# A two-layer transformer on eight cores: an order of work for each engine, PSUM banks in one pool, context transposed in HBM, and one selector matmul for each stack

**Profile.** How to read it: one execution, slowest core, us unless ns; L and a number is a source line. 1 busy time by engine, 2 the same in 40 slices (tenths; PEclk the granted TensorE clock), 3 DMA queues, 4 the chain that set the end, 5 groups by cost and what they waited for, 6 DMA issues and landing times.

```text
span 468.1 us, 9248 instructions; the slowest of 8 cores (455.2 to 468.1 us)
## 1 busy us (share of the span) xinstructions
PE 422.4 (90%) x3309; PEld 343.0 (73%) x3309; DVE 342.1 (73%) x758; ACT 266.2 (57%) x544; POOL 129.6 (28%) x138
## 2 busy tenths in 40 slices
PE   2889969988879999979999999999999989979995
PEld 1867959865557766659988788887887756669884
DVE  0679888998699896897773777787778866545354
ACT  8424623695247666537564586874567546437580
POOL 2251503022332010142235530015252000165670
PEclk9999997999988999999999999999999979999999
DMA  8778567466443410041886766716432620024651
GB/s 178 171 229 226 167 166 235 142 185 157 145 143 106 109 38 24 2 146 54 236 243 200 194 197 197 198 43 180 120 114 47 172 60 1 1 68 122 188 183 39
DMA packets 32902, 63.47 MB, mean 136 GB/s; under 512 B 4205, under 2 KB 4205, under 8 KB 32859
## 3 DMA queue, kind: packets, MB, share of 16 engines
q1 hardware_dynamic: 32859, 62.90, 47.6%
HBM read 54.74 MB, written 3.53 MB: 124 GB/s over the span
## 4 chain that ended last, share of the span: by engine, by line
PE 61%; DVE 16%; DMA 8%; ACT 5%; POOL 3%; issue 3%; SPq 2%; DVEq 0%; ACTq 0%
PE wk L68 10%; PE wk L70 9%; PE wk L69 9%; PE ps_s L805 5%; PE ps_o L825 4%; DMA sb_craw<-ctxw 4%; PE ps_o L828 4%; PE wk L775 3%; PE wk L710 3%; DVE sb_mx L1004 2%; DMA sb_kstc<-kflat 2%; DMA kflat<-sb_srck 2%; DVE sb_xm L1025 2%; PE ps_s L68 2%; PE ps_o L69 2%
## 5 line engine op out<-in xcount | busy, mean ns | idle before, releaser
L1229 POOL TENSOR_TENSOR sb_w_lo_parts<-sb_raw,sb_w_hi_parts 128x512 fp32r<-128x512 f32 x63 | 85.3, 1366 | 138.2 <-ACT sb_w_hi_parts L1089 138.0
L1173 ACT ACTIVATE sb_pt<-ps_s 125x448 f32<-125x448 f32 (+1 forms) x128 | 63.4, 542 | 36.5 <-PE ps_s L805 34.7
L1089 ACT ACTIVATE sb_w_hi_parts<-sb_raw 128x512 fp32r<-128x512 f32 x112 | 67.1, 628 | 25.9 <-DMA sb_raw<-main 21.2
L1004 DVE TENSOR_REDUCE sb_mx<-wk 112x1 f32<-112x376 f32 x128 | 61.5, 542 | 11.5 <-PE wk L775 11.1
L805 PE MATMUL ps_s<-sb_qst,sb_kstc 98*125 98x224 f32 (+1 forms) x256 | 46.9, 294 | 3.8 <-ACT sb_pt L1173 3.1
L805 PEld LDWEIGHTS ps_s<-sb_qst,sb_kstc 98*125 98x125 f32 (+1 forms) x256 | 36.4, 189 | 15.3 <-issue 5.9
L883 DVE TENSOR_TENSOR sb_w_lo_parts<-sb_raw,sb_w_hi_parts 128x512 fp32r<-128x512 f32 x49 | 37.2, 776 | 7.0 <-ACT sb_w_hi_parts L1089 6.2
L775 PE MATMUL wk<-sb_kstc,sb_qst 96*112 96x376 f32 x128 | 37.8, 384 | 4.5 <-DMA sb_kstc<-kflat 1.7
L878 DVE CUSTOM_DVE_ANT_0 sb_raw<-sb_raw,sb_cond_row 128x512 f32<-128x512 f32 x48 | 35.9, 778 | 5.5 <-DMA sb_raw<-main 5.5
L1047 DVE TENSOR_TENSOR sb_qst<-sb_xm,sb_qst 128x224 fp32r<-128x224 f32 x32 | 19.0, 592 | 27.7 <-ACT sb_qst L1194 27.4
L828 PE MATMUL ps_o<-sb_pt,sb_ones 125*32 125x224 f32 (+1 forms) x512 | 36.8, 360 | 0.0
(11 more groups left out here) (146 smaller groups left out, 1090.9 us busy)
## 6 DMA issues: line engine op xcount, KB each, us to landing
sb_raw<-main SPq DMA_DIRECT2D x160, 256.0 KB, 3.4
sb_kstc<-sb_srck SPq DMA_DIRECT2D x48, 93.8 KB, 2.2
sb_kstc<-kflat SPq DMA_DIRECT2D x12, 375.0 KB, 5.4
sb_craw<-ctxw SPq DMA_DIRECT2D x16, 256.0 KB, 4.4
kflat<-sb_srck SPq DMA_DIRECT2D x4, 750.0 KB, 7.0
sb_row_bias<-rows SPq DMA_DIRECT2D x4, 224.0 KB, 4.3
sb_ctx_raw<-ctx SPq DMA_DIRECT2D x1, 672.0 KB, 10.3
sb_ctx_raw<-ctx SPq DMA_DIRECT2D x1, 448.0 KB, 7.8
```

The lines of the kernel that those rows point to most:

```text
L1004: dve.tensor_reduce(mx2[:, u // 4, u // 2 % 2, u % 2:u % 2 + 1], wk[0:TP, b, 0:HALF], AX.X, ALU.max).then_inc(s.max_free, 1)
L1089: act.activation(split_chunk(c)[0], raw[:, i % RAW, :], ACT.Copy).then_inc(s.w_hi, 1)
L1173: act.activation(probs(p, g, c)[:, j, :, :], ps_s[0:kp, nth[e] % 2, 0:2 * N].rearrange("p (a n) -> p a n", a=2), ACT.Exp, scale=SCALE).the ...
L1229: pool.tensor_tensor(lo, raw[:, i % RAW, :], f32(hi), ALU.subtract).then_inc(s.w_lo_pool, 1)
```

**Old kernel.**

| | us |
|---|---|
| time, median of 3 (lowest to highest) | 469.68 (466.11 to 482.77) |
| span of the profiled execution, slowest core | 468.1 (cores 455.2 to 468.1) |
| TensorE busy in it | 422.4 (90%) |
| VectorE busy | 342.1 (73%) |
| ScalarE busy | 266.2 (57%) |
| GpSimd busy | 129.6 (28%) |
| chain that ended last, by engine | TensorE 61%, VectorE 16%, DMA 8%, ScalarE 5%, GpSimd 3%, issue 3% |

**Computes.**

```python
# x (8, 224, 512), cond (8, 512), ctx (8, 750, 512), float32; 16 heads of 32
# layer 0, with e = cond; layer 1, with c = silu(cond) and context = layernorm(ctx)
xn = _adaln(x, noise_emb, ln1_w, ln1_b)          # norm, * (1 + gamma(e)) + beta(e)
q, k, v = jnp.split(xn @ qkv_w.T, 3, axis=-1)
q = _rope(q.reshape(B, L, N_HEADS, HEAD_DIM))
k = _rope(k.reshape(B, L, N_HEADS, HEAD_DIM))
x = x + _attn(q, k, v) @ sa_out_w.T              # 224 keys
xn = _adaln(x, noise_emb, ln2_w, ln2_b)
q = _rope((xn @ q_w.T).reshape(B, L, N_HEADS, HEAD_DIM))
...                                              # 750 keys: rope(context @ k_w.T), context @ v_w.T
x = x + _attn(q, k, v) @ ca_out_w.T
xn = _adaln(x, noise_emb, ln3_w, ln3_b)
x = x + (_gelu(xn @ ffn_w1.T + ffn_b1) @ ffn_w2.T + ffn_b2)   # 2048 hidden
```

**Patch.**

- Each engine has its own order of events (601 for VectorE, 591 for TensorE, 470 for ScalarE, 259 for the DMA queue, 105 for GpSimd) in place of the common one, and a table names the bank of every use of PSUM. All eight banks are one pool.
- Low parts are written over the raw chunk in its slot: 11 slots of raw and low parts with 8 of high parts, 7 and 5 for context weights. GpSimd makes 76 of 112 weight chunks' low parts (63 before) and 11 of 16 context chunks' (7 before). The low parts of keys and of attention outputs, 15 of 32 of them VectorE's before, are now all VectorE's.
- Context of layer 0 is loaded already transposed, in six parts, and its rows again later for layer 1. `cond`, the row biases, `x` and the context rows are laid out in HBM with 128 partitions, and no DMA broadcasts over partitions.
- The high part of a projection goes to half of the partitions of a tile and the low part to the other half, so that one selector matmul builds what two built, and 96 of 192 are left.
- Rotary products, attention outputs and gelu are kept in PSUM in place, and biases are added while splitting. gelu's second pass waits for its first.
- The maximum is kept as its negative, in one tensor of 53 words a head, by reductions of a few columns.
- The 61 filler matmuls of 512 columns go. There are 35 of 448 columns in TensorE's order (letter z), and six of 32x32 by 448 ahead of the context value projections of layer 0.
- TensorE leaves out a wait for a count that an earlier wait of its own had reached.

The core of the diff ("..." marks what is left out):

```diff
-RAW, SLOTS = 5, 7
-CRAW, CSLOTS = 2, 5
+LO_SLOTS, HI_SLOTS = 11, 8
+CLO_SLOTS, CHI_SLOTS = 7, 5
...
-WORK_BANKS, Y_BANKS = 4, (2, 3)
-BUSY = {("k", 0, 0, "K", 1): 7, ("k", 0, 0, "Q", 0): 4, ("k", 0, 0, "Q", 1): 3, ("f", 0, 2, "K"): 2, ("t", 0, 0, 0): 7,
-        ("x", 1, 0): 10, ("f", 1, 0, "Q"): 6, ("t", 1, 0, 0): 2, ("x", 4, 0): 4, ("x", 5, 0): 10, ("u", 5, 0): 6}
+BANKS = 8
+ORDER = dict(
+    SP="""
+CCXXXXTXXTCCxCCckwwwwwwwwLwCwwwLLLLLLLLLLLwwwwwwCwwLLLwwLLLLLLLLwLwwZRwwwwbwwwwwwwwwwwwwCLCLZRwwCwwwwwwwLCLCCLLwCwwwwwwwwwwwwwwwwwwwwwwwwwwwwwwwwwwwww
...
+        self.events = {}
+        for engine, per in kinds.items():
+            left = {LETTERS[engine][kind]: iter(es) for kind, es in per.items()}
+            self.events[engine] = [next(left[letter]) for letter in "".join(ORDER[engine].split())]
+        self.banks, self.held_by, last = {}, {}, {}
+        free = iter(int(b) for b in "".join(BANK_TABLE.split()))
+        for e in self.events["PE"]:
+            self.banks[e] = [next(free) for _ in range(banks_of(e))]
+            self.held_by[e] = [last.get(b) for b in self.banks[e]]
+            for i, b in enumerate(self.banks[e]):
+                last[b] = (e, i)
...
-        raw = sb("raw", [P, RAW, CHUNK])
-        w_hi, w_lo = sb("w_hi_parts", [P, SLOTS, CHUNK], F32R), sb("w_lo_parts", [P, SLOTS, CHUNK], F32R)
-        craw = sb("craw", [P, CRAW, CHUNK])
-        cw_hi, cw_lo = sb("cw_hi_parts", [P, CSLOTS, CHUNK], F32R), sb("cw_lo_parts", [P, CSLOTS, CHUNK], F32R)
-        wk = psum("wk", [P, WORK_BANKS, 512])
-        ps_s = psum("ps_s", [P, 2, 512])
-        ps_o_all = psum("ps_o", [P, 2, 512])
-        ps_o, ps_sum = ps_o_all[:, 0, 0:N], ps_o_all[:, 1, 0:N]
-        ps_u = [ps_s[:, 0, 0:N], ps_s[:, 1, 0:N], ps_o, ps_sum]
-        ps_y = wk[:, Y_BANKS[0]:Y_BANKS[0] + TT]
+        raw_at = nc.sbuf_base
+        w_lo, cw_lo = sb("w_lo_parts", [P, LO_SLOTS, CHUNK], F32R), sb("cw_lo_parts", [P, CLO_SLOTS, CHUNK], F32R)
+        raw_all = nc.alloc_sbuf_tensor_at("sb_raw", [P, LO_SLOTS + CLO_SLOTS, CHUNK], F32, offset=raw_at)
+        w_hi, cw_hi = sb("w_hi_parts", [P, HI_SLOTS, CHUNK], F32R), sb("cw_hi_parts", [P, CHI_SLOTS, CHUNK], F32R)
+        ps = ctx.enter_context(nc.psum_tensor("ps", [P, BANKS, 512], F32))
...
-            def load_ctx(n, part, done):
-                tiles = slice(*CTX_LOADS[n]) if n is not None else slice(0, CT)
-                sp.dma_start(ctx_raw[part, tiles, :], io["ctx"].rearrange("(t p) d -> p t d", p=CP)[part, tiles, :]).then_inc(done, 16)
+                if kind == "cx":
+                    i = e[1]
+                    sp.dma_start(ctx_raw[:, i, 0:KT * CP], io["ctxt"][:, i, :]).then_inc(s.ctx_in[i], 16)
+                elif kind == "cr":
+                    if e[1] == 0:
+                        sp.wait_ge(s.ctx_lo, at(("cxl", 0, CT - 1)))
+                    tiles = slice(*ROW_LOADS[e[1]])
+                    sp.dma_start(ctx_raw[:, tiles, :], io["ctx"][:, tiles, :]).then_inc(s.rows_in[e[1]], 16)
+                elif kind == "cl":
+                    i = e[1]
+                    if i >= CLO_SLOTS:
...
-            def keep_busy(e):
-                for _ in range(BUSY.get(e, 0)):
-                    pe.matmul(ps_s[:, 0, :], selector[:, 0:P], selector[:, 0:512], start=True, stop=True)
+            def need(signal, count):
+                if reached.get(signal.name, 0) < count:
+                    pe.wait_ge(signal, count)
+                    reached[signal.name] = count
+            def claim(e, i=0):
+                for free in bank_free(e, i):
+                    need(*free)
+                return bank(e, i)
+            def pause(e, to):
+                if narrow(e):
+                    need(s.act_const, PICKS)
+                for _ in range(narrow(e)):
+                    pe.matmul(to[0:HD, 0:2 * 7 * HD], selector[0:HD, 0:HD], selector[0:HD, :], start=True, stop=True)
+                elif kind == "z":
+                    need(s.act_const, PICKS)
+                    pe.matmul(claim(e)[:, 0:2 * 7 * HD], selector[:, 0:P], selector[:], start=True, stop=True)
...
-                        j = 2 * pair + jj
-                        for part in range(2):
-                            c0 = (7 * j + SEL[kd, ("hi", "lo")[part]]) * HD
-                            mm = pe.matmul(to[0:STACK, jj * N:(jj + 1) * N], selector[:, c0:c0 + STACK], src[:, unit(e), part, :],
-                                           start=(part == 0), stop=(part == 1))
+                        c0 = (7 * jj + SEL[kd, pair]) * HD
+                        mm = pe.matmul(to[0:STACK, jj * N:(jj + 1) * N], selector[:, c0:c0 + STACK], src[:, unit(p, g, kd), pair, :],
+                                       start=True, stop=True)
...
-                    dve.tensor_tensor(fa[:, n_, :], b, cos[:, 0:N], ALU.mult).then_inc(s.f_cos, 1)
-                    one = ago(e, 1)
-                    if one:
-                        dve.wait_ge(s.f_flat, at("f_flat", one))
-                    dve.stream_shuffle(fs[:], b, SWAP).then_inc(s.f_shuf, 1)
-                    dve.wait_ge(s.f_shuf, at("f_shuf", e))
-                    dve.tensor_tensor(fs[:], fs[:], sin[:, 0:N], ALU.mult).then_inc(s.f_sin, 1)
-                    dve.wait_ge(s.f_sin, at("f_sin", e))
-                    dve.tensor_tensor(fa[:, n_, :], fa[:, n_, :], fs[:], ALU.add).then_inc(s.f_flat, 1)
-                elif kind == "h":
-                    dve.wait_ge(s.f_hi, at("f_hi", e))
+                    dve.tensor_tensor(fs[:, n_, :], b, sin[:, 0:N], ALU.mult).then_inc(s.f_sin, 1)
+                    dve.wait_ge(s.f_sin, at(e))
+                    dve.tensor_tensor(b, b, cos[:, 0:N], ALU.mult).then_inc(s.f_cos, 1)
...
+                    dve.tensor_tensor(b, b, fs2[:, n_, :], ALU.add).then_inc(s.f_flat, 1)
+                elif kind == "fl":
+                    _, p, g, kd = e
+                    b, n_ = bank(("f", p, g, kd))[:, 0:N], unit(p, g, kd)
+                    for pair in range(2):
+                        here, other = SIDES[pair], SIDES[1 - pair]
+                        hi, lo = src[here, n_, pair, :], src[other, n_, pair, :]
+                        dve.wait_ge(s.f_hi, at(("fh", p, g, kd), 2, pair))
+                        if p < 3:
+                            dve.tensor_tensor(lo, b[here], f32(hi), ALU.subtract).then_inc(s.f_lo, 1)
+                        else:
+                            dve.scalar_tensor_tensor(lo, b[here], col(f"b{kd}{p}", g)[here], f32(hi), ALU.add, ALU.subtract).then_inc(s.f_lo, 1)
...
-                        dve.tensor_copy(mhl[:, hs, :, STACK], mx[:, hs, :]).then_inc(s.m_top, 1)
-                        dve.wait_ge(s.m_top, at("m_top", e))
-                        dve.tensor_tensor(mhl[:, hs, :, STACK + 1], mx[:, hs, :], mhl[:, hs, :, STACK], ALU.subtract).then_inc(s.m_ready, 1)
+                    dve.tensor_reduce(halves[:, hs, :, TOP], shift[:, hs, :, of], AX.X, ALU.max, negate=True).then_inc(s.m_top, 1)
+                        dve.tensor_reduce(halves[:, hs, :, LOW], shift[:, hs, :, TOP // 2:MAX + 1:MAX - TOP // 2], AX.X, ALU.add, negate=True).then_inc(s.m_ready, 1)
...
-                    act.activation(hf[:, f % 2, :], ps_u[f % 4], (ACT.Gelu, ACT.Gelu_apprx_tanh)[p // 3], bias=col(f"b1_{p // 3}", f)).then_inc(s.g_flat, 1)
-                    if f >= HS:
-                        act.wait_ge(s.dn_done, at("dn_done", ("dn", p, f - HS)))
-                    act.activation(hh[:, f % HS, :], ps_u[f % 4], (ACT.Gelu, ACT.Gelu_apprx_tanh)[p // 3], bias=col(f"b1_{p // 3}", f)).then_inc(s.g_hi, 1)
+                    act.activation(hh[:, f % HS, :], b, (ACT.Gelu, ACT.Gelu_apprx_tanh)[p // 3], bias=col(f"b1_{p // 3}", f)).then_inc(s.g_hi, 1)
+                    act.wait_ge(s.g_hi, at(e))
+                    act.activation(b, b, (ACT.Gelu, ACT.Gelu_apprx_tanh)[p // 3], bias=col(f"b1_{p // 3}", f)).then_inc(s.g_flat, 1)
...
-    own = [dict(x=a["x"][c], ctx=a["ctx_1024"][c], cond=a["cond_1024"][c])
+def transposed(ctx):
+    return np.ascontiguousarray(ctx.T.reshape(KT, P, CT, CP).transpose(1, 2, 0, 3).reshape(P, CT, KT * CP))
+    own = [dict(x=by_partitions(a["x"][c], TP), ctx=by_partitions(a["ctx_1024"][c], CP), ctxt=transposed(a["ctx_1024"][c]), cond=np.ascontiguousarray(np.broadcast_to(a["cond_1024"][c], (P, D))))
...
```

More of the change, by code:

```diff
@@ L129 @@
[L129 to L143 removed]
+CONDS = [c for c in MAIN if c[0] in ("mod", "gate")]
+SPLIT_AT = {c: i for i, c in enumerate(SPLIT)}
@@ L148, in events_by_kind @@
     projections = [(p, g, kd) for p in attention for g in range(NG) for kd in ("KQ" if p in own else "Q")]
     groups = [(p, g) for p in attention for g in range(NG)]
+    halves = [g + (half,) for g in groups for half in range(2)]
     slices = [(p, f) for p in ffn for f in range(FC)]
@@ L152, in events_by_kind @@
     ctx_tiles = [(p, g, c) for p, g in groups for c in range(CT // 2 if p in cross else 1)]
-    rest = dict(
[L154 to L163, removed]
@@ L177, in make_schedule @@
```

(79 more changed lines are left out.)

1035 lines of the change are left out of this document (539 added, 496 removed).

**Forecast.** The prediction took TensorE, busy 422.4 of 468.1 us, to bound the kernel. It took 22 us of work, 7 us of idle time at the start and 6 us for orders and pool from 469.7, giving 434 us (417 to 453).

**Outcome.** The kernel now needs 9.2% less time.

| | before | after |
|---|---|---|
| time, median (lowest to highest), us | 467.99 (466.11 to 482.77) | 423.89 (423.23 to 425.70) |
| ratio | 1 | 0.908, 95% interval 0.904 to 0.912 |
| spans of the cores in the profiled execution | 455.2 to 468.1 | 415.7 to 421.5 |
| mean granted clock of the slowest core | 0.974 | 0.991 |
| TensorE busy, us, its matmuls | 422.4, 3309 | 390.6, 3169 |

In several executions, whatever the kernel, two or more cores ran at a granted clock of 0.82 to 0.93 and took 10 to 40 us longer; the ratios leave such executions out where others are left, and where that touches a median, the text compares the cores at 0.97 and above.

The account below looks back on a forecast made before the run.

Parts of the forecast that it names:

- The two halves of its sum: Whole kernel: 22 us from TensorE work that disappears, and 7 and 6 us from TensorE idle time.
- Half of the selector matmuls go, 13.1 us: Matmuls that build the stacks: 192 cost 26.3 us of TensorE time; half of them go, saving 13.1 us.
- The context transposes, 6.0 us: Layer 0: the 24 context transposes on TensorE take 6.0 us and go.
- The fillers, 3 us of 8.9: TensorE: 61 fillers (17.9 us) become 35 shorter ones (9.0 us); 3 us counted for fillers and transposes, which stand in waits.
- 7 us of idle time back in the first 60 us: Start: context arriving transposed, with seven chunks in flight where two could, takes back 7 of 13.9 us TensorE idle time.
- 6 us for the orders and the pool: Outside the start: each engine's own order and eight banks in one pool take 6 of the other 32 us idle.
- the start's share: First 60 us: 7 us of TensorE idle time taken back by context loaded transposed and more chunks in flight.
- Reached waits left out are worth almost nothing: TensorE: leaving out reached waits gains almost nothing, as the sequencer hardly shows in the chain.
- gelu's second pass now waits for the first: Gelu, counted against the change: its low part waits for two ScalarE passes in a row; no size given.
- the last layers' norms: Last layers, counted against the change: their norms still stall both engines; no size given.
- Slower, if VectorE's new order doesn't fit: Boundaries of head groups: TensorE waits, its clock falls, 45 us more idle against 35 won, about 480 us; slower 0.04.

**Why the forecast held, and where its sum was wrong.**

**Main cause.** The kernel went from 467.99 to 423.89 us because TensorE, which bounds it, has fewer and shorter stalls; that it has less work counts for less. With all of TensorE's removed work put back into the changed kernel (192 selector matmuls, 24 transposes of the context, as many filler columns as before) it still took 432.97 us. So 9 of the 44 us come from TensorE's work that went, and 35 from the rest of the change: each engine's own order, the table of banks, the slots, the layouts in HBM, and VectorE's lighter work (324.0 us of busy time for 342.1). Between the profiled executions (468.1 us before, 429.8 with the work put back) layer 0's self-attention is 17.9 us shorter, and the two cross-attentions are 6.3 and 12.2.

Two parts of the 35 have prices of their own. With the pool parted during the two cross-attentions (three banks for scores, five for all else, each use on the bank that is free first by the trace) the kernel took 443.44 us, 19.6 more, all of it in those two phases. The kernel before had its banks parted in another way, so this shows what banks can cost there, and not what they did cost. With VectorE's dependent steps put directly behind each other, its other order kept, cores at a clock of 0.97 and above took some 13 us more. On the one looked at, 5.8 us lay in layer 0's self-attention. These prices needn't add, and they were taken with the other parts at their new values.

What the order of TensorE, ScalarE and the DMA queue is worth alone stays open, as does the effect of 11 slots for chunks. Open, too, is VectorE's lighter work: no run put it back, its busy time in layer 0's self-attention is 79.4 us for 91.0, and most of that phase's 17.9 us has no price from any run.

**The time and the direction: right, the time in part by luck.** 434 us (417 to 453) was forecast. The two halves of its sum missed in opposite directions, as the following shows.

**"Half of the selector matmuls go, 13.1 us": mis-sized.** The group's busy time fell by 9.8 us, not by half, since a matmul of the 96 left counts for 0.17 us where one of 192 counted for 0.14. With each of the 96 done twice again, the kernel took 428.19 us, 4.3 more by medians and 6 by the ratios to the kernel before. So busy time was also taken for path time. 9.6 us of busy time came back, and 4.6 us of idle time went: the second of each pair fills part of a wait that TensorE has anyway.

**"The context transposes, 6.0 us": nearly.** With the context loaded as rows and transposed on TensorE again, the kernel took 428.07 us with all cores at 0.97 and above, 4.2 more. Half of the transposes ran in the wait ahead of the first projection, which began at 12.2 us as against 12.1. So it isn't for want of transposes that this projection begins earlier than in the kernel before (16.0 us). That leaves the finer loads of the context and the slots for more context chunks in flight, which no run took back.

**"The fillers, 3 us of 8.9": too much.** The new fillers take 10.2 us, not 9.0, and the six narrow matmuls, which the sum leaves out, take 2.3. The changed kernel without its 35 fillers took 424.59 us, not to be told from 423.89; all of the removed work together is worth 9.1 us where 22 were forecast.

**"7 us of idle time back in the first 60 us": wrong in place.** TensorE is idle there for 12.3 us (60 - 47.7) where it was for 13.9. Its three waits for context rows, 9.9 us, turned into one of 12.1 us before the first matmul. What came back is the time of the phase: self-attention of layer 0 ends at 98.0 us for 119.7, of which 3.8 us go back when the removed work is put back (101.8).

**"6 us for the orders and the pool": this step failed.** All that isn't TensorE's work, the start's share and VectorE's lighter work included, is worth 35 where 13 (7 and 6) were forecast. The term was read from TensorE's idle time, 31.8 us outside the start, as if that were all that stalls can cost. But stalls also stand in the busy time. With nearly the same work as before (3324 matmuls for 3309) the changed kernel left TensorE busy for 407.0 us, not 422.4. Part of that is the clock: the slowest core was granted 0.974 before, and 0.991 with the work put back. If the time below full clock was at half, that is 2 x 0.026 x 468 = 24 us at half speed for 8, and half of each is lost, so an estimate of 8 of the 15.4 us. The rest is most likely stalls that don't show as idle, which these two kernels don't measure by themselves. That there are such stalls is shown by the kernel with its banks parted: in the second cross-attention, at a granted clock of 1.00 in both, the same 731 matmuls were busy for 77.3 us there and for 72.0 in the changed kernel.

The group of the scores shows the same, 256 matmuls in each of three kernels. Before (out, operands, shapes, count | busy us, mean ns | idle):

```profile
L805 PE MATMUL ps_s<-sb_qst,sb_kstc 98*125 98x224 f32 (+1 forms) x256 | 46.9, 294 | 3.8 <-ACT sb_pt L1173 3.1
```

after:

```profile
L777 PE MATMUL ps<-sb_qst,sb_kstc 99*125 99x224 f32 (+1 forms) x256 | 42.4, 283 | 1.1 <-ACT sb_qst L1185 0.7
```

and with the pool parted in cross-attention:

```profile
L777 PE MATMUL ps<-sb_qst,sb_kstc 99*125 99x224 f32 (+1 forms) x256 | 48.0, 296 | 3.8 <-ACT sb_pt L1193 1.9
```

The idle time before them is 3.8, 1.1 and 3.8 us, but the busy time moves as well, 46.9, 42.4 and 48.0 us. In the parted pool the scores wait seven times for exponentials (ACT sb_pt), 1.9 us in all, at 547 ns for each exponential.

The Trainium skill's page "Perfetto Trace Analysis", under "Identifying the Most-Contended Engine", calls matmul busy share a poor measure of how close TensorE is to its limit, since its instructions are pipelined. The pairs of numbers above agree that it is poor; what they show in it is stalls and low clock. The same page, under "Matmuls", has independent groups rotate through PSUM banks, so that emptying one overlaps the next group's matmuls. The 19.6 us for three banks and five in place of a pool of eight agree. They add that which bank a rotation names can matter more than how many there are: with the same parting, but with banks named by longest ago used, the kernel took 558.31 us for 443.44.

**"Reached waits left out are worth almost nothing": right.** With all 1245 waits in place of 684, cores at a clock of 0.98 and above took 415.4 to 423.7 us, for 415.5 to 423.9 without.

**"gelu's second pass now waits for the first": no cost seen.** The feed-forward phases took 58.5 and 56.4 us for 60.6 and 56.9 before. TensorE is idle for 7.4 us of the 56.4, where the forecast expected the last layers' norms to stall it still; what the norms alone cost wasn't measured.

**"Slower, if VectorE's new order doesn't fit": did not come.** TensorE is idle for 30.9 us for 45.7, at a clock of 0.991 for 0.974. A loss of that kind can be had from the banks: with the same orders, scores kept to three banks in cross-attention and every bank named by longest ago used, the kernel took 558.31 us, at a clock of 0.866.

Why the sum came out near all the same: 13 us too much for TensorE's work (22 for 9) against 22 too little for all the rest (13 for 35). The range held since the two errors offset each other, which is luck.

**What to carry to other kernels.**

- Where an engine is 90% busy, ask what of its busy time is stalls and low clock before calling idle time all that a better order can win. Here nearly equal work took 422.4 and 407.0 us of busy time. Compare the mean and the busy time of one group of matmuls across stages or kernels.
- Price removed work by putting it back into the new kernel: of the selector matmuls' 13.1 us by the rows, 4 to 6 were on the path. And put back the other engines' work too, before naming what is left: here VectorE's was not, and 35 us stay with several causes at once.
- In a pool of PSUM banks given out ahead of time, name the bank that will be free first by measured release times, not the one used longest ago. Two tables, for the same work in the same orders and with the same limit on scores, took 558 and 443 us.

**What the runs showed of the hardware.**

The clock mostly follows the stalls. In the first cross-attention it was granted at 0.96 in 77.0 us with the pool, and at 0.91 in 90.8 us with the pool parted. In the second it stayed at 1.00 with the pool parted, though the phase took 80.7 us for 72.3. Over the whole kernel the mean on the slowest core was 0.991 in the changed kernel. It was 0.866 with the pool parted and banks named by longest ago used (558.31 us), and 0.829 with one common order for all engines and banks named by longest ago used (616.05 us). TensorE's busy time for the same 3169 matmuls was 390.6, 450.7 and 458.1 us. So a stall can be paid twice, once as itself and once in matmuls at the lower of the two clock levels, 1.2 GHz instead of 2.4. The Trainium skill's page "TensorE: Matmul & The Clock Gate", under "A second HAM failure mode: psum-queue depth-cycling", tells of a kernel whose cycling through PSUM banks left small gaps between groups of matmuls and made the clock swing between its two levels. The parted pool agrees in the first cross-attention, with 0.96 going to 0.91, and not in the second, with 1.00 in both.
